# Weight loads onto 128 partitions per transfer, bias2 turned on TensorE, and the first layer ahead of base_up's transposes

## The chip, the cores and the metric

The kernel runs on one core of a Trainium2 chip. The metric is the device time of one launch, in microseconds (us). The engines named below are TensorE (PE, with its weight loads as PEld), VectorE (DVE), ScalarE (ACT), GpSimd (POOL) and SyncE (SP). SP, ACT and POOL issue the transfers between memory and the chip's buffers; the core's sixteen DMA engines carry them.

## The reference

The input `x` has 8 sequences of 1024 tokens with 512 channels. A small net makes low-rank factors from `cond`, a mixer uses them on every token, and an LSTM runs over the mixed tokens.

```
c = layernorm(cond) * gamma + beta
h = gelu(c @ W1 + bias1)
w = h @ W2 + bias2                      # (8, 16384): a1, b1, a2, b2, each (8, 512, 8)
mid = gelu(x @ base_down + (x . a2) . b2)
x = x + x + mid @ base_up^T + a1 . (b1 . mid)
z_t = x_t @ Wx + b + h_{t-1} @ Wh       # LSTM of 512 cells, 1024 steps in a row
x = x + h_t
```

`W2` is 33.5 MB, `Wh` and `Wx` are 4.2 MB each, `W1`, `base_up` and `base_down` 1.05 MB each, `bias2` has 16384 values. Everything is float32 in memory.

## The kernel before

The program is written out by hand, engine by engine, with semaphores. It has two blocks. The first prepares everything that does not depend on `x`; the second runs the 1024 steps. All engines meet between them.

**The first block.** SP issues its transfers in the order in which they are written: `cond`, gamma, beta, `W1`, `base_up`, then `Wh` (lines 206 and 207), then the first two tiles of `W2`. `W2` is cut into 16 tiles of 2 MB (512 rows by 1024 columns), and three buffers hold them, `w2_sb[0]` to `w2_sb[2]`; `W1` and `base_up` stand in the third until they are used. So SP waits for the first layer (`hid_ps`) and base_up's transposes (`bup_ps`), then issues tile 2, then `base_down` (lines 214 and 215), and then one tile of `W2` each time TensorE is done with the tile three before it (lines 216 to 223). POOL issues `Wx` (lines 252 and 253) into the place of `Wh`, when VectorE has split all of `Wh` (`wlo_ok`).

`Wh`, `Wx` and `base_down` are put into lanes: row 128 q + 32 B + p of the matrix goes to partition 32 q + p, block B. `lanes` (line 48) makes four transfers of a matrix, one for each q: 32 partitions, and on each of them four rows.

TensorE (line 400 on) transposes `cond` and `b`, then waits for `base_up` and transposes it (line 414), then transposes the normed `cond` (line 420) and runs the first layer (line 429), four groups of four matmuls into one bank, each group after ScalarE's gelu of the group before. Then it waits for `Wh` and runs the initial state's product (line 439), and then the tiles of `W2` (`tile`, line 446, matmuls in line 454): tile w waits for its load and for VectorE's transpose of tile w-3 (`ad_tr`).

VectorE finds the largest value of `Wh` (line 315), makes scales, waits for `bias2` (line 333), and splits `Wh` into two 16-bit halves in four parts (lines 336 and 340); after each part it takes one tile of `W2`'s product (`take_tile`, line 299: transpose, then the sum with `bias_u`). Then it takes tiles 4 to 7, waits for all of `Wx` (line 360), takes tiles 8 to 11 with a part of `Wx` each, and tiles 12 to 15. `bias2` is loaded by ACT in runs of eight values (line 392).

**The second block.** TensorE, VectorE, ScalarE and GpSimd each run a loop over pairs of 32 steps; TensorE's begins in line 752. Two pieces of the mixer are computed ahead of the loop.

Of the kernel before, what the change touches and what calls it, by code (L numbers as in the profile page):

```python
# [6 lines left out]
ACT = mybir.ActivationFunctionType  # L7
# [6 lines left out]
P = 128  # L14
# [9 lines left out]
def lowrank_mixer_then_lstm(nc, x, cond, base_up, base_down, ln_gamma, ln_beta, W1, bias1,  # L24
# [8 lines left out]
    NB, T, D = x.shape  # L33
    KC = D // P
    G = Wh.shape[1] // D
    R = W2.shape[1] // D // 4
    NG4 = G * D
    TB = 32
    NBLK = T // TB
# [4 lines left out]
    WT = 4 * KC  # L44
# [2 lines left out]

    def lanes(w):

        return [w[P * q:P * (q + 1), :].rearrange("(B p) n -> p B n", p=32) for q in range(KC)]  # L50

    def in_lanes(ap):

# [6 lines left out]
    with ExitStack() as ctx:  # L60
# [3 lines left out]
        def sem(name):  # L64
            return ctx.enter_context(nc.semaphore(name))
# [28 lines left out]
        at = [0]  # L94
# [18 lines left out]
        wx32 = wh32  # L113
        NW = 3
        w2_sb = [take(P, KC, P * R) for _ in range(NW)]
        bup, w1_sb = (w2_sb[2][:, 2 * i:2 * i + 2, :].rearrange("p a (b n) -> p (a b) n", b=2) for i in range(2))
        bias_u = take(P, WT, R)
        ft = take(P, R, 32)
        a2_n = take(P, KC, BR)
        a1_n = take(P, KC, 2, BR)  # L120
        b2_n = take(P, KC, 2, BR)
        a2_t = take(BR, D)
# [26 lines left out]
        ld_wx = sem("ld_wx")  # L149
        ld_bup = sem("ld_bup")  # L150
        ld_bias2 = sem("ld_bias2")
        ld_w2 = [sem(f"ld_w2_{i}") for i in range(NW)]
        ad_ps = sem("ad_ps")
        ad_zero = sem("ad_zero")
# [43 lines left out]
        with nc.Block() as block:  # L198
            @block.sync
            def _(sp):  # L200
                sp.dma_start(cond_sb, cond).then_inc(ld_cond, 16)
                sp.dma_start(gam, ln_gamma.partition_broadcast(NB)).then_inc(ld_small, 16)
                sp.dma_start(bet, ln_beta.partition_broadcast(NB)).then_inc(ld_small, 16)
                sp.dma_start(w1_sb, W1.rearrange("(c p) n -> p c n", p=P)).then_inc(ld_w1, 16)
                sp.dma_start(bup, base_up.rearrange("(c p) n -> p c n", p=P)).then_inc(ld_bup, 16)
                for q, rows in enumerate(lanes(Wh)):
                    sp.dma_start(wh32[32 * q:32 * q + 32], rows).then_inc(ld_wh, 16)
                for i in range(2):
                    sp.dma_start(w2_sb[i], w2_v[i]).then_inc(ld_w2[i], 16)

                sp.wait_ge(hid_ps, KC)
                sp.wait_ge(bup_ps, KC)
                sp.dma_start(w2_sb[2], w2_v[2]).then_inc(ld_w2[2], 16)
                for q, rows in enumerate(lanes(base_down)):
                    sp.dma_start(based[32 * q:32 * q + 32], rows).then_inc(ld_based, 16)
                with sp.Fori(1, WT // NW) as r:
                    for i in range(NW):
                        sp.wait_ge(ad_ps, r * NW + (i + 1 - NW))
                        sp.sem_inc(pace["sp"], 1)
                        sp.dma_start(w2_sb[i], w2_v[bass.ds(r * NW + i, 1)].rearrange("a p c n -> p (a c) n")  # L220
                                     ).then_inc(ld_w2[i], 16)
                sp.wait_ge(ad_ps, WT - NW)
                sp.dma_start(w2_sb[0], w2_v[WT - 1]).then_inc(ld_w2[0], 16)
                for m in range(2):
                    load_x(sp, m, m)

                sp.wait_ge(ld_based, 16 * KC)

            @block.gpsimd
            def _(pool):  # L230
                nc.gpsimd.memset(ident[:], 0.0).then_inc(ident_zero, 1)
                pool.wait_ge(ident_zero, 1)
                nc.gpsimd.affine_select(out=ident[:], in_=ident[:], compare_op=ALU.not_equal, fill=1.0,
                                        base=0, pattern=[[-1, P]], channel_multiplier=1).then_inc(ident_ok, 1)

                nc.gpsimd.memset(own[0:BR], 1.0).then_inc(own_step, 1)
                pool.wait_ge(own_step, 1)
                nc.gpsimd.affine_select(out=own[0:BR], in_=own[0:BR], compare_op=ALU.is_ge, fill=0.0, base=0,
                                        pattern=[[-R, NB], [0, TB]], channel_multiplier=1).then_inc(own_step, 1)
                pool.wait_ge(own_step, 2)  # L240
                nc.gpsimd.affine_select(out=own[0:BR], in_=own[0:BR], compare_op=ALU.is_ge, fill=0.0, base=R - 1,
                                        pattern=[[R, NB], [0, TB]], channel_multiplier=-1).then_inc(own_step, 1)
                pool.wait_ge(own_step, 3)
                pool.dma_start(own[BR:2 * BR], own[0:BR]).then_inc(ld_own, 16)

                pool.wait_ge(wmax_ok, 5)
                nc.gpsimd.partition_all_reduce(wexp, winv, P, RMAX).then_inc(wmax_all, 1)
                pool.wait_ge(ld_own, 16)

                pool.wait_ge(wlo_ok, 2 * KC)  # L250
                pool.wait_ge(h0_ps, 1)
                for q, rows in enumerate(lanes(Wx)):
                    pool.dma_start(wx32[32 * q:32 * q + 32], rows).then_inc(ld_wx, 16)
                pool.wait_ge(ld_wx, 16 * KC)

            @block.vector
            def _(dve):
# [41 lines left out]
                def take_tile(w):  # L299

                    j, q = w // KC, w % KC
                    if w > 0:
                        dve.wait_ge(fac_ok, w + min(w, KC) + max(w - 3 * KC, 0))
                    dve.wait_ge(ad_ps, w + 1)
                    nc.vector.transpose(ft.rearrange("p a b -> p (a b)"), banks[4 + w % NW][:, 0:32 * R]).then_inc(ad_tr, 1)
                    dve.wait_ge(ad_tr, w + 1)
                    for dst in ((a1_n[:, q, 0], a1_n[:, q, 1]), (b1_c[:, q],), (a2_n[:, q],), (b2_n[:, q, 0], b2_n[:, q, 1]))[j]:
                        nc.vector.tensor_tensor(dst.rearrange("p (b r) -> p r b", r=R), ft[:, :, 0:NB],
                                                bias_u[:, w, :].unsqueeze(2).to_broadcast([P, R, NB]),
                                                ALU.add).then_inc(fac_ok, 1)  # L310


# [17 lines left out]
                nc.vector.tensor_scalar(gate_scale[:], wexp, 1.0 / (W_TOP * H_SCALE), None, ALU.mult).then_inc(ws_step, 1)  # L330
                dve.wait_ge(ws_step, 7)

                dve.wait_ge(ld_bias2, 16)
                for kb in range(KC):
                    for lo, hi, sc in ((0, 3 * D, w_scale_h), (3 * D, 4 * D, w_scale)):
                        nc.vector.tensor_scalar(wh_hi[:, kb, lo:hi], wh32[:, kb, lo:hi], sc[:, 0:1], None,
# [45 lines left out]
            @block.scalar  # L382
            def _(act):
                with nc.allow_non_contiguous_dma("512 bias values, once"):
                    act.dma_start(b1_sb, bias1.rearrange("(c p) -> p c", p=P)).then_inc(ld_bias, 16)

                bv = b.rearrange("(u v q h r) -> h u q v r", u=2, v=2, q=KC, h=2)
                for h in range(2):
                    for gp in range(2):
                        act.dma_start(brow[8 * h + 4 * gp:8 * h + 4 * gp + 4, :].rearrange("q (v r) -> q v r", v=2),  # L390
                                      bv[h, gp]).then_inc(ld_bias, 16)
                act.dma_start(bias_u, bias2.rearrange("(w p r) -> p w r", p=P, r=R)).then_inc(ld_bias2, 16)
                act.wait_ge(ln_step, 3)
                nc.scalar.activation(sdev, veps, ACT.Sqrt).then_inc(sdev_ok, 1)
                act.wait_ge(ld_bias, 16 * 5)
                for i in range(KC):
                    act.wait_ge(hid_ps, i + 1)
                    nc.scalar.activation(hidT[:, i, :], banks[0][:, 64 + i * NB:64 + (i + 1) * NB], ACT.Gelu,
                                         bias=b1_sb[:, i:i + 1]).then_inc(hid_ok, 1)
            @block.tensor  # L400
            def _(pe):
# [6 lines left out]
                pe.wait_ge(ld_bias, 16 * 5)  # L408
                nc.tensor.transpose(banks[1][:, 64:64 + NCB], brow, ident[0:NCB, 0:NCB]).then_inc(condT_ps, 1)

                pe.wait_ge(ld_bup, 16)
                for lc in range(KC):
                    for kc in range(KC):
                        mm = nc.tensor.transpose(banks[4 + lc][:, kc * P:(kc + 1) * P], bup[:, kc, lc * P:(lc + 1) * P],
                                                 ident[:])
                    mm.then_inc(bup_ps, 1)

                pe.wait_ge(cn_ok, 1)
                for c in range(KC):
                    mm = nc.tensor.transpose(banks[0][:, c * NB:(c + 1) * NB], cn[:, c * P:(c + 1) * P], ident[0:NB, 0:NB])  # L420
# [2 lines left out]
                pe.wait_ge(cT_ok, 1)  # L423
                pe.wait_ge(ld_w1, 16)
                for i in range(KC):
                    if i:
                        pe.wait_ge(hid_ok, i)
                    for c in range(KC):
                        mm = nc.tensor.matmul(banks[0][:, 64 + i * NB:64 + (i + 1) * NB], w1_sb[:, c, i * P:(i + 1) * P], cT[:, c, :],
                                              start=(c == 0), stop=(c == KC - 1))  # L430
                    mm.then_inc(hid_ps, 1)

                pe.wait_ge(condT_ok, 1)
                pe.wait_ge(ld_wh, 16 * KC)
# [154 lines left out]
        with nc.Block() as block:  # L589
# [67 lines left out]
            def _(pe):  # L657
# [91 lines left out]
                pe.wait_ge(state_ok, 5)  # L749
                pe.wait_ge(h0_in, 1)  # L750

                with nc.Fori(0, NBLK // 2, engines=[mybir.EngineType.PE], hint_back_edge=True) as r:
                    for blk in range(2):
                        n = 2 * r + blk
                        for s in range(TB):
# [235 lines left out]
```

## Time and profile before

| | us |
|---|---|
| time before, median of 3 runs | 4156.32 |
| lowest and highest of the 3 | 4150.59, 4158.80 |
| the profiled execution | 4151.06 |
| its span in the profile | 4149.3 |
| granted clock of TensorE, share of the full one | 0.991 |

The span is the time from the first instruction to the last; the profiled execution's own time has 1.8 us more, which lies around it. Times in rows are counted from the span's start. A row of the timeline says when a group of instructions begins, how long it lasts, the engine, the line, what it writes and reads, and in brackets how long the engine was idle before and what ended that. An `SPq`, `ACTq` or `POOLq` row is the issue of a transfer, not the transfer. Names are the program's: `arena` is the large buffer in which the weights of the first block stand, `bank` is an accumulator bank.

### The profile page before, as it was taken

What the parts mean: (1) busy time and instruction counts of PE and PEld (TensorE: products, weight loads), DVE (VectorE), ACT (ScalarE), POOL (GpSimd) and SP (SyncE); (2) the same over time, 40 slices, a digit from 0 to 9 for tenths busy, and PEclk for the clock granted to TensorE, in tenths of its full rate; (3) what the DMA queues carried; (4) which work ended last, traced back from release to release, by engine and by line L of the source; (5) the groups of instructions that cost most, each with busy time, mean ns of one, the idle gap of its engine ahead of it and who ended that gap; (6) DMA issues with size and microseconds to landing.
All of it is one profiled execution on the core that took longest, in us unless ns stands there. A gap on an engine that the chain in (4) does not pass through costs nothing.

```text
span 4149.3 us, 186212 instructions
## 1 busy us (share of the span) xinstructions
PE 3996.3 (96%) x75725; PEld 3202.8 (77%) x75725; DVE 2731.7 (66%) x14932; ACT 1543.0 (37%) x6815; POOL 474.4 (11%) x1305
## 2 busy tenths in 40 slices
PE   4899999999999999999999999999999999999998
PEld 1477777877777887777787777778777778877776
DVE  3256666666666666666666666666666666666666
ACT  0033333333333433333333333333333333333333
POOL 0101111111111111111111111111111111111111
PEclk7999999999999999999999999999999999999999
DMA  9400000000000000000000000000000000000000
GB/s 289 164 10 8 11 13 14 11 13 13 5 14 13 13 11 13 14 5 14 13 11 13 13 10 9 14 13 10 13 13 6 12 13 13 11 14 13 6 13 18
DMA packets 90918, 93.09 MB, mean 22 GB/s; under 512 B 9625, under 2 KB 79257, under 8 KB 89025
## 3 DMA queue, kind: packets, MB, share of 16 engines
q1 hardware_dynamic: 86800, 76.62, 6.4%
q8 instruction: 612, 10.03, 1.0%
q0 software_dynamic: 608, 4.26, 0.4%
q14 instruction: 258, 2.11, 0.2%
q10 hardware_dynamic: 2640, 0.08, 0.0%
HBM read 63.56 MB, written 17.30 MB: 19 GB/s over the span
## 4 chain that ended last, share of the span: by engine, by line
PE 90%; DVE 5%; issue 1%; ACT 1%; POOL 0%; DVEq 0%; POOLq 0%
PE bank L729 45%; PE bank L716 25%; PE bank L677 6%; PE bank L699 6%; PE bank L741 5%; DVE zt L874 2%; PE bank L682 1%; PE bank L704 1%; DVE z L879 1%; PE bank L665 1%; PE bank L689 1%; DVE parts L886 1%; ACT gt L800 1%; DVE h_st L915 0%; DVE h_st L902 0%
## 5 line engine op out<-in xcount | busy, mean ns | idle before, releaser
L729 PE MATMUL bank<-wh_hi,h_st 128*32 128x256 f16 x32768 | 1867.1, 274 | 51.5 <-DVE h_st L915 51.3
L729 PE MATMUL bank<-wh_lo,h_st 128*32 128x256 f16 x32768 | 1858.1, 273 | 2.0 <-issue 1.7
L874 DVE STREAM_TRANSPOSE zt<-bank 128x256 f32<-128x256 f32 x2048 | 912.5, 446 | 745.1 <-PE bank L729 738.5
L800 ACT ACTIVATE gt<-z 128x64 f32<-128x64 f32 x2048 | 524.9, 256 | 2066.3 <-DVE z L879 1919.6
L716 PE MATMUL bank<-arena,wx_l 128*128 (+1 forms) x4224 | 1191.2, 404 | 5.1 <-issue 3.1
L729 PEld LDWEIGHTS bank<-wh_hi,h_st 128*32 128x32 f16 x32768 | 874.9, 96 | 342.3 <-DVE h_st L915 316.3
L716 PEld LDWEIGHTS bank<-arena,wx_l 128*128 128x128 f32 x4224 | 717.2, 189 | 281.9 <-issue 222.6
L729 PEld LDWEIGHTS bank<-wh_lo,h_st 128*32 128x32 f16 x32768 | 880.4, 97 | 20.8 <-issue 5.7
L641 POOL COPY arena<-hc 128x32 f32 x1024 | 247.0, 241 | 3460.5 <-DVE hc L907 3460.5
L886 DVE SCALAR_TENSOR_TENSOR parts<-gt 128x32 f32<-128x32 f32 x2048 | 393.7, 192 | 242.1 <-ACT gt L800 242.1
L811 ACT ACTIVATE tc<-gt 128x16 f32<-128x16 f32 x2048 | 424.1, 207 | 276.2 <-DVE gt L893 276.2
L879 DVE TENSOR_TENSOR z<-zt 128x64 f32<-128x64 f32 x2048 | 464.6, 227 | 35.2
L902 DVE TENSOR_TENSOR h_st<-os,tc 128x16 f16<-128x16 f32 x2048 | 354.8, 173 | 161.1 <-ACT tc L811 161.1
L805 ACT ACTIVATE os<-gt 128x16 f32<-128x16 f32 x2048 | 442.2, 216 | 32.2
L915 DVE TENSOR_TENSOR h_st<-hc,h_st 128x16 f16<-128x16 f32 x2048 | 358.2, 175 | 34.9
L907 DVE TENSOR_TENSOR hc<-os,tc 128x16 f32<-128x16 f32 x2048 | 345.3, 169 | 0.0
L893 DVE SCALAR_TENSOR_TENSOR gt<-parts 128x16 f32<-128x16 f32 x2048 | 345.2, 169 | 0.0
L793 ACT ACTIVATE arena<-bank,bias_z 128x256 f32<-128x256 f32 x528 | 301.6, 668 | 36.2 <-PE bank L716 36.2
L677 PE MATMUL bank<-arena,based 128*128 128x256 f32 x1088 | 301.5, 380 | 6.5 <-DVE arena L845 6.5
L741 PE MATMUL bank<-ident,arena 128*128 128x128 f32 x2048 | 307.2, 273 | 0.0
L699 PE MATMUL bank<-arena,baseu 128*128 128x256 f32 x1088 | 300.2, 379 | 0.0
L741 PEld LDWEIGHTS bank<-ident,arena 128*128 128x128 f32 x2048 | 256.6, 141 | 51.5
(108 smaller groups left out, 1441.4 us busy)
## 6 DMA issues: line engine op xcount, KB each, us to landing
arena<-in_L_cond_W_dram SPq DMA_DIRECT2D x16, 2048.0 KB, 17.1
arena<-in_x_dram SPq DMA_DIRECT2D x140, 128.0 KB, 3.1
out_dram<-arena SPq DMA_DIRECT2D x264, 64.0 KB, 1.8
arena<-in_L_cond_Wh_dram SPq DMA_DIRECT2D x4, 1024.0 KB, 20.9
arena<-in_L_cond_Wx_dram POOLq DMA_DIRECT2D x4, 1024.0 KB, 21.9
arena<-in_L_cond_W_dram SPq DMA_DIRECT2D x1, 1024.0 KB, 5.8
arena<-in_L_cond_base_up_dram SPq DMA_DIRECT2D x1, 1024.0 KB, 9.9
based<-in_L_cond_base_down_dram SPq DMA_DIRECT2D x4, 256.0 KB, 17.7
```

Source lines behind the costliest of these rows:

```text
L677: nc.tensor.matmul(mix_out(5 + lc)[:, 0:TOK], based[:, term, lc * P:(lc + 1) * P], xT[:, term, :], start=(term == 0), stop=False)
L699: nc.tensor.matmul(mix_out(10 + B)[:, 0:TOK], baseu[:, term, B * P:(B + 1) * P], midT[:, term, :], start=(term == 0), stop=False)
L716: mm = nc.tensor.matmul(proj_bank[i][:, 0:TOK], wx_l[:, kb, 2 * turn + i, :], x2s[:, bass.ds((m & (XS - 1)) * KC + kb, 1), :].rearrange("p ...
L729: mm = nc.tensor.matmul(z_bank[n_half][32 * q:32 * q + 4 * NB, 0:256], h_st[:, parity, kb, :], wh_v[part][:, kb, :, q, 64 * n_half:64 * n_ ...
L741: nc.tensor.matmul(z_bank[half][:, gp * P:(gp + 1) * P], xz[:, buf, 2 * half + gp, pair_at, :], ident[:], start=(gp == 0), stop=True, is_t ...
L800: nc.scalar.activation(gt[half][:, 0:8, :], z[half][:], ACT.Tanh, scale=gate_s).then_inc(gt_ok[half], 1)
L805: nc.scalar.activation(os_[half][:], gt[half][:, 4:6, :], ACT.Copy, bias=0.5 * H_SCALE, scale=0.5 * H_SCALE)
L811: nc.scalar.activation(tc[half][:], cell2[half], ACT.Tanh, scale=0.5).then_inc(tc_ok[half], 1)
L874: nc.vector.transpose(zt[half][:].rearrange("p a b -> p (a b)"), z_bank[half][:, 0:256]).then_inc(zt_ok[half], 1)
L879: nc.vector.tensor_tensor(z[half][:], zt[half][:, :, 2 * NB * par:2 * NB * par + NB], zt[half][:, :, 2 * NB * par + NB:2 * NB * (par + 1)] ...
L886: nc.vector.scalar_tensor_tensor(out=parts[half][:], in0=gt[half][:, 0:4, :], scalar=1.0, in1=gt[half][:, 6:10, :], op0=ALU.add, op1=ALU.m ...
L915: nc.vector.tensor_tensor(h_st[:, 1 - par, ch, hi + NB:hi + 2 * NB], hc[:, par, ch, :], h_st[:, 1 - par, ch, hi:hi + NB], ALU.subtract).th ...
```

## The change

1. `lanes` cuts a matrix the other way. One transfer takes block B of all four q: it writes 128 partitions with one row on each, where it wrote 32 partitions with four rows on each. There are still four transfers of a matrix, with the same bytes, from the same queues. On the memory side a transfer now runs over q (4, outermost), then p (32), then the row.
2. `bias2` is loaded as 16 rows of 1024 values into `bias_w`; TensorE turns it with eight transposes into bank 1, and VectorE copies it from there to `bias_u`, whose two inner dimensions change places.
3. On TensorE the transposes of the normed `cond` and the first layer stand ahead of base_up's transposes. The four groups of the first layer go to banks 4 to 7, so that no group waits for a gelu; base_up's transposes use the same banks afterwards, each after its gelu. ScalarE computes one gelu of eight values early (`warm`).
4. TensorE's loop of the second block is placed so that its first instruction stands at slot 204 of a block of instructions (`head_slot`).

```diff
     def lanes(w):
-        return [w[P * q:P * (q + 1), :].rearrange("(B p) n -> p B n", p=32) for q in range(KC)]
+        return [w.rearrange("(q B p) n -> B q p n", q=KC, p=32)[B] for B in range(KC)]
...
-        bias_u = take(P, WT, R)
+        bias_u = take(P, R, WT)
+        warm = take(NB, 1)
...
-                for q, rows in enumerate(lanes(Wh)):
-                    sp.dma_start(wh32[32 * q:32 * q + 32], rows).then_inc(ld_wh, 16)
+                for B, rows in enumerate(lanes(Wh)):
+                    sp.dma_start(wh32[:, B, :], rows).then_inc(ld_wh, 16)
...
-                for q, rows in enumerate(lanes(base_down)):
-                    sp.dma_start(based[32 * q:32 * q + 32], rows).then_inc(ld_based, 16)
+                for B, rows in enumerate(lanes(base_down)):
+                    sp.dma_start(based[:, B, :], rows).then_inc(ld_based, 16)
...
-                for q, rows in enumerate(lanes(Wx)):
-                    pool.dma_start(wx32[32 * q:32 * q + 32], rows).then_inc(ld_wx, 16)
+                for B, rows in enumerate(lanes(Wx)):
+                    pool.dma_start(wx32[:, B, :], rows).then_inc(ld_wx, 16)
...
-                dve.wait_ge(ld_bias2, 16)
+                dve.wait_ge(bu_ps, 1)
+                nc.vector.tensor_copy(bias_u, banks[1][:, 128:256].rearrange("p (r w) -> p r w", r=R)).then_inc(bu_ok, 1)
+                dve.wait_ge(bu_ok, 1)
...
-                act.dma_start(bias_u, bias2.rearrange("(w p r) -> p w r", p=P, r=R)).then_inc(ld_bias2, 16)
+                act.dma_start(bias_w, bias2.rearrange("(w n) -> w n", w=WT)).then_inc(ld_bias2, 16)
                 act.wait_ge(ln_step, 3)
                 nc.scalar.activation(sdev, veps, ACT.Sqrt).then_inc(sdev_ok, 1)
+                nc.scalar.activation(warm, veps, ACT.Gelu)
...
+                pe.wait_ge(ld_bias2, 16)
+                pe.wait_ge(condT_ok, 1)
+                for r in range(R):
+                    mm = nc.tensor.transpose(banks[1][:, P + WT * r:P + WT * (r + 1)],
+                                             bias_w.rearrange("w (p r) -> w r p", r=R)[:, r], ident[0:WT, 0:WT])
+                mm.then_inc(bu_ps, 1)
                 pe.wait_ge(ld_bup, 16)
                 for lc in range(KC):
+                    pe.wait_ge(hid_ok, lc + 1)
...
-                with nc.Fori(0, NBLK // 2, engines=[mybir.EngineType.PE], hint_back_edge=True) as r:
+                with nc.Fori(0, NBLK // 2, engines=[mybir.EngineType.PE], hint_back_edge=True,
+                             head_slot={mybir.EngineType.PE: 204}) as r:
```

On SP the transfers of the first block stand in this order before (the shape is that of the buffer's side; `in_L_cond_W_dram` is `W1` in line 204 and `W2` from line 209 on):

```order
L204 DMA arena<-in_L_cond_W_dram 128x4x512
L205 DMA arena<-in_L_cond_base_up_dram 128x4x512
L207 DMA arena<-in_L_cond_Wh_dram 32x4x2048 x4
L209 DMA arena<-in_L_cond_W_dram 128x4x1024 x2
L213 DMA arena<-in_L_cond_W_dram 128x4x1024
L215 DMA based<-in_L_cond_base_down_dram 32x4x512 x4
```

And in the changed kernel:

```order
L208 DMA arena<-in_L_cond_W_dram 128x4x512
L209 DMA arena<-in_L_cond_base_up_dram 128x4x512
L211 DMA arena<-in_L_cond_Wh_dram 128x1x2048 x4
L213 DMA arena<-in_L_cond_W_dram 128x4x1024 x2
L217 DMA arena<-in_L_cond_W_dram 128x4x1024
L219 DMA based<-in_L_cond_base_down_dram 128x1x512 x4
```

The order and the counts stay; the shapes of `Wh` and `base_down` change (and so does that of `Wx` on POOL).

On TensorE the first block begins in this way before (`x16` counts instructions of one kind in a row):

```order
L406 MATMUL bank<-ident,arena 128x8 x4
L409 MATMUL bank<-ident,arena 128x16
L414 MATMUL bank<-ident,arena 128x128 x16
L420 MATMUL bank<-ident,arena 128x8 x4
L429 MATMUL bank<-arena 128x8 x16
L439 MATMUL bank<-arena 8x256 x32
```

And in the changed kernel:

```order
L413 MATMUL bank<-ident,arena 128x8 x4
L416 MATMUL bank<-ident,arena 128x16
L420 MATMUL bank<-ident,arena 128x8 x4
L427 MATMUL bank<-arena 128x8 x16
L434 MATMUL bank<-ident,arena 128x16 x8
L441 MATMUL bank<-ident,arena 128x128 x16
L451 MATMUL bank<-arena 8x256 x32
```

The sixteen transposes of `base_up` (128x128) have moved behind the first layer (128x8 x16), and the eight transposes of `bias2` (128x16 x8) stand between the two. The initial state's product (8x256 x32) stays behind all of them.

## Rows read from the trace of the kernel before

**Rows 1.** Page: the span, and its engines' busy time, share, instructions
```profile
span 4149.3 us, 186212 instructions
PE 3996.3 (96%) x75725; PEld 3202.8 (77%) x75725; DVE 2731.7 (66%) x14932; ACT 1543.0 (37%) x6815; POOL 474.4 (11%) x1305
```

**Rows 2.** Busy time by stretch; last columns TensorE's granted clock, DMA share, GB/s
```profile
core 0: us, PE busy (x) PEld busy (x) DVE busy (x) ACT busy (x) POOL busy (x), PEclk, DMA share, GB/s
13.00:32.00 19.00, 9.93 (x50) 9.13 (x49) 4.04 (x8) 2.35 (x5) 0.00 (x0) 0.68 1.02 206
32.00:62.00 30.00, 17.99 (x168) 5.06 (x172) 27.09 (x37) 0.00 (x0) 0.38 (x1) 0.84 1.04 354
62.00:98.00 36.00, 11.10 (x93) 2.53 (x86) 4.08 (x15) 0.00 (x0) 2.36 (x4) 0.69 1.02 285
72.00:88.00 16.00, 0.51 (x8) 0.19 (x12) 0.00 (x0) 0.00 (x0) 0.00 (x0) 0.58 1.02 246
98.00:138.00 40.00, 31.31 (x256) 9.08 (x254) 10.77 (x32) 0.00 (x0) 0.00 (x0) 0.95 1.02 410
```

**Rows 3.** Waits up to 160 us: who waited for whom, us in total, times, longest
```profile
DVE arena L305 <- PE bank L454: 71.3, 13, 20.3
PE bank L454 <- DMA arena<-in_L_cond_W_dram: 48.5, 15, 17.2
...
DVE arena L315 <- DMA arena<-in_L_cond_Wh_dram: 11.8, 1, 11.8
...
DVE wh_hi L336 <- DMA arena<-in_L_cond_bias_dram: 1.4, 1, 1.4
```

**Rows 4.** Timeline of the first block: Wh's arrival, W2 tiles 3 and 15, Wx's issue, the end
```profile
32.59 8.86 DVE L315 TENSOR_REDUCE arena<-arena 128x1 f32<-128x2048 f32 x4 [11.81 <-DMA arena<-in_L_cond_Wh_dram]
...
61.30 3.86 PE L454 MATMUL bank<-arena,hidT 128*8 128x256 f32 x32 [5.73 <-DMA arena<-in_L_cond_W_dram]
...
62.90 2.37 POOL L253 DMA_DIRECT2D arena<-in_L_cond_Wx_dram  x4 [20.73 <-issue]
...
145.95 3.86 PE L454 MATMUL bank<-arena,hidT 128*8 128x256 f32 x32 [3.43 <-DMA arena<-in_L_cond_W_dram]
...
153.60 13.79 POOL L645 MEMSET arena<- 128x8192 f32 x2 [88.33 <-POOLq L198]
```

**Rows 5.** DMA issues up to 260 us: count, KB each, median us from issue to landing
```profile
arena<-in_L_cond_Wh_dram SPq DMA_DIRECT2D x4, 1024.0 KB, 20.9
...
arena<-in_L_cond_base_up_dram SPq DMA_DIRECT2D x1, 1024.0 KB, 9.9
based<-in_L_cond_base_down_dram SPq DMA_DIRECT2D x4, 256.0 KB, 17.7
arena<-in_L_cond_b_dram ACTq DMA_DIRECT2D x4, 2.0 KB
arena<-in_L_cond_bias_dram ACTq DMA_DIRECT2D x1, 64.0 KB, 41.4
arena<-in_L_cond_bias_dram ACTq DMA_DIRECT2D x1, 2.0 KB
arena<-in_cond_dram SPq DMA_DIRECT2D x1, 16.0 KB
```

**Rows 6.** Timeline: base_up's transposes, first layer, issue of W2 tile 2
```profile
12.30 3.67 PE L414 MATMUL bank<-ident,arena 128*128 128x128 f32 x16 [3.71 <-DMA arena<-in_L_cond_base_up_dram]
...
16.78 1.06 PE L429 MATMUL bank<-arena 128*128 128x8 f32 x8 [0.28 <-DVE arena L288]
...
25.66 0.37 SPq L213 DMA_DIRECT2D arena<-in_L_cond_W_dram  x1
...
153.05 0.28 DVE L379 COPY h_z<-bank 128x128 f32<-128x128 f32 x1
```

**Rows 7.** Line 253, the transfers of Wx: from issue to landing
```profile
DMA to landing us min/median/max: 13.4/21.9/30.5
```

**Rows 8.** Waits of TensorE in the whole span: the step's first matmul, line 716
```profile
PE bank L716 <- issue: 3.1, 15, 0.3
```

More of the change, by code:

```diff
@@ L116, in lowrank_mixer_then_lstm @@
         bup, w1_sb = (w2_sb[2][:, 2 * i:2 * i + 2, :].rearrange("p a (b n) -> p (a b) n", b=2) for i in range(2))
-        bias_u = take(P, WT, R)
+        bias_u = take(P, R, WT)
+        warm = take(NB, 1)
         ft = take(P, R, 32)
         a2_n = take(P, KC, BR)
+        bias_w = arena[0:WT, at[0]:at[0] + P * R]
         a1_n = take(P, KC, 2, BR)
@@ L151, in lowrank_mixer_then_lstm @@
         ld_bias2 = sem("ld_bias2")
+        bu_ps = sem("bu_ps")
+        bu_ok = sem("bu_ok")
         ld_w2 = [sem(f"ld_w2_{i}") for i in range(NW)]
@@ L308, in take_tile @@
                         nc.vector.tensor_tensor(dst.rearrange("p (b r) -> p r b", r=R), ft[:, :, 0:NB],
-                                                bias_u[:, w, :].unsqueeze(2).to_broadcast([P, R, NB]),
+                                                bias_u[:, :, w].unsqueeze(2).to_broadcast([P, R, NB]),
                                                 ALU.add).then_inc(fac_ok, 1)
@@ L397, in _ @@
                     act.wait_ge(hid_ps, i + 1)
-                    nc.scalar.activation(hidT[:, i, :], banks[0][:, 64 + i * NB:64 + (i + 1) * NB], ACT.Gelu,
+                    nc.scalar.activation(hidT[:, i, :], banks[4 + i][:, 0:NB], ACT.Gelu,
                                          bias=b1_sb[:, i:i + 1]).then_inc(hid_ok, 1)
@@ L409, in _ @@
                 nc.tensor.transpose(banks[1][:, 64:64 + NCB], brow, ident[0:NCB, 0:NCB]).then_inc(condT_ps, 1)
[L411 to L416, printed above, removed]
                 pe.wait_ge(cn_ok, 1)
@@ L425, in _ @@
                 for i in range(KC):
-                    if i:
-                        pe.wait_ge(hid_ok, i)
                     for c in range(KC):
-                        mm = nc.tensor.matmul(banks[0][:, 64 + i * NB:64 + (i + 1) * NB], w1_sb[:, c, i * P:(i + 1) * P], cT[:, c, :],
+                        mm = nc.tensor.matmul(banks[4 + i][:, 0:NB], w1_sb[:, c, i * P:(i + 1) * P], cT[:, c, :],
                                               start=(c == 0), stop=(c == KC - 1))
                     mm.then_inc(hid_ps, 1)
+                pe.wait_ge(ld_bias2, 16)
[4 more added lines that the diff above has]
+                mm.then_inc(bu_ps, 1)
+                pe.wait_ge(ld_bup, 16)
+                for lc in range(KC):
+                    pe.wait_ge(hid_ok, lc + 1)
+                    for kc in range(KC):
+                        mm = nc.tensor.transpose(banks[4 + lc][:, kc * P:(kc + 1) * P], bup[:, kc, lc * P:(lc + 1) * P],
+                                                 ident[:])
+                    mm.then_inc(bup_ps, 1)
                 pe.wait_ge(condT_ok, 1)
```

## Prediction

> **What bounds the kernel now.** I read the page's span and engines first [rows 1]. TensorE is busy in 96% of 4149.3 us, so the 1024 steps of the second block are bound by TensorE, and almost nothing that the change edits stands there. The edits stand in the first block, which ends when VectorE and GpSimd start the second at 153.60 [rows 4]. So I read that block alone, by stretches [rows 2]. The DMA share is 1.02 to 1.04 in each of them, that is, the sixteen engines always have something under way; yet what they move goes from 206 GB/s while `Wh` travels (13 to 32) over 354 and 285 to 410 GB/s once only `W2` is left (98 to 138). A busy share of 1.0 at half the bytes says that the engines are held up in the transfers, not that they lack work. Then the waits [rows 3]: TensorE waits 48.5 us for `W2`, VectorE 71.3 us for TensorE's products of it and 11.8 us for `Wh`. The timeline shows the order [rows 4]: `Wh` is in at 32.59, `W2`'s tile 3 starts at 61.30 after a wait for its load, and tile 15 at 145.95 after one more. The first block is bound by transfers from end to end; its arithmetic hides beside them.
>
> A check of this: `Wh` follows `base_up`, which is in at 12.30 [rows 6], and 4.19 MB at 206 GB/s take 20.4 us, which gives 32.7; the trace has 32.59. The rate of one DMA engine follows from the same stretches: 410/16 = 25.6 GB/s where nothing is in the way, and 206/16 = 12.9 GB/s while the rows of `Wh` are written, 32 partitions to a transfer.
>
> **Part 1, the loads in lanes.** The bytes, the count and the order of the transfers stay. What changes is the shape, and with it how a transfer is dealt to the sixteen engines. Before, a transfer of `Wh` runs over 32 partitions outermost on both sides. Now the buffer's side runs over 128 partitions, but the memory's side over q, four, outermost, since the rows of different q lie 128 rows apart and q and p can't be one dimension. Does the count of four limit how many engines carry it? The trace has a hint [rows 5]: transfers with 16 or more in their outermost count (`Wh`, `base_up`, `base_down`, `bias2`) have a time from issue to landing; `cond`, over 8 rows, and `b`, over 4, have none. (`bias1`, over 128, has none either, but it counts on the semaphore of `b`.) I take this to mean that the short ones are not dealt to sixteen engines, so that their landing looks different in the records. I choose this reading: a transfer of `Wh` is dealt by q to four engines, the same four each time, 32 rows of 8 KB to each.
>
> The Trainium skill says so outright (page "DMA: Bandwidth & Descriptors", section "Why a DMA increments its semaphore by 16 and not by 1"): a transfer uses the largest number up to 16 that divides the outermost count of both sides, and from SP these are the lowest engines. By it 4 and 128 give four engines, and the sum is the one below; without it, with all sixteen at their full rate, it is that of the first rival.
>
> The sum, then. Each of four engines carries 1.05 MB of `Wh`, from 12.30 on. At 25.6 GB/s that is 41.0 us; at 12.9 GB/s it is 81.5 us. I take 12.9, the rate at which this same matrix moves today into partitions that lie together: now each engine writes 32 neighbouring partitions, and the four walk in step. (The middle of the stretch with `Wx`, 72 to 88, has 246 GB/s [rows 2], 15.4 to an engine; that would be 68.2.) So `Wh` lands at 93.8. Tiles 0 to 2 of `W2` stand behind it in the same queue; the twelve other engines are done with their shares early, but a tile is in only when the four have carried theirs: 2.10 MB at 410 GB/s are 5.12 us a tile, 15.4 us for three, to 109.2. `base_down` comes next, issued behind tile 2: 262 KB to each of the four, 20.4 us at 12.9, to 129.6. Tile 3 is behind it: SP issues it when TensorE is done with tile 0, at about 103, so it waits in the queue and is in at 134.7. Before, it was in at 61.30. The first block is later by **73.4 us** at this point.
>
> VectorE does not set this: from `Wh`'s arrival to the issue of `Wx` it has 62.90 - 32.59 = 30.3 us of work [rows 4], so it would be at the same place at 124, ahead of 134.7. What comes after tile 3 took 153.60 - 61.30 = 92.3 us and was bound by transfers; the same tiles and `Wx` remain. I leave it at 92.3. `Wx` is the open term: POOL issues it, its last transfer landed 30.5 us after an issue [rows 7], so about 95 us. If its four transfers go to different fours of engines, it is carried by all sixteen and costs what it did, or up to 11.0 us less (the 36 us from 62 to 98 moved at 285 where 410 is possible: 36 x (1 - 285/410)). If they all go to the same four at 12.9, it takes 81.5 us instead of some 32.4, and 49.1 more lie ahead of tiles 8 to 11, which VectorE takes only with parts of `Wx`. I take 0, between the two.
>
> **Part 2, bias2.** Removed: VectorE's wait of 1.4 us for it [rows 3] and a transfer of 64 KB in runs of eight values, 41.4 us from issue to landing [rows 5]. Added: eight small transposes on TensorE, of the kind that takes 3.67/16 = 0.23 us at most [rows 6], in its idle time before `Wh`; one copy on VectorE, as L379's 128x128 from a bank, 0.28 us [rows 6]. The wait that goes is behind `Wh`'s arrival and ahead of the split, and what follows waits for `W2` at 61.30 anyway. On the path: 0. If VectorE were the path it would be -1.1. The new waits on VectorE (`bu_ps`) and TensorE (`ld_bias2`) have `base_up`'s transposes, `W2` tile 2's issue and the split behind them; a load over 16 rows is short, and if it took the old 41.4 us, `Wh`'s 93.8 would cover it.
>
> **Part 3, the first layer ahead.** `base_up`'s transposes start at 12.30 and take 3.67, the first layer stands at 16.78 with a gelu between its groups, and SP issues tile 2 at 25.66 [rows 6]. The new order may bring that issue to some 19. It gains nothing: tile 2 is queued behind `Wh` either way. If the waits for the gelus made it later, anything up to 93.8 would be covered. 0; by itself, with `Wh` in at 32.59, the same.
>
> **Part 4, the loop's place.** In all, TensorE waits 3.1 us for instructions at the step's first matmul, 15 times and 0.3 us at most [rows 8]. That is all there is to win: -3.1. What a worse place would cost the trace does not show; 15 turns by 0.3 to 0.5 would be 5 to 8. I take 0.
>
> **Sum.** 4151.06 + 73.4 = 4224.5 us for the profiled execution. The median is 4156.32, 5.3 above that execution, so about 4230.
>
> **The rivals.** *Sixteen engines.* If the transfers are dealt to all sixteen, each now writes partitions from all over the buffer, and the loss of today's stretches may go: 19 us at 206 instead of 410 lose 9.5, 30 us at 354 lose 4.1, 36 us at 285 lose 11.0, together 24.6 us. All of it is on the path, since the block is bound by transfers: 4126.5 for the profiled execution, about 4131 to the median, faster. For it: the full rate in 98 to 138, with 128 partitions to a transfer. Against it: those transfers have 128 outermost on both sides, and these do not. Chance 0.18.
>
> *Four engines that are covered.* The four run at 25.6 GB/s: `Wh` in at 53.3, three tiles 68.7, `base_down` 78.9, tile 3 84.0, which is +22.7; `Wx` gains its 11.0, so +11.7, 4163. For it to come out within 0.2% it must gain some us more, by `bias2` and the loop. Within the forecast's mechanism this is its low end; that it sinks below the bound I give 0.06.
>
> *Slower, by the loop alone.* Sixteen engines, but no gain in rate, and 15 turns of the loop at +0.5: +8, 4159. It decides only if a turn costs more than 0.5. It is in the 0.06.
>
> **How the numbers follow.** The forecast, four engines, has 0.76. Its low end is the covered case, 4163 less the loop's 3.1: 4160. Its high end adds `Wx`'s 49.1: 4151.06 + 73.4 + 49.1 = 4273.6, and 5.3 to the median: 4279. The sixteen engines (0.18) lie outside, so the range from 4160 to 4279 holds close to 8 in 10. About 0.2% (8.3 us) is what a measurement of this kernel can tell from no change. Faster 0.18, same 0.06, slower 0.76.
>
> **What would show it.** Four engines: a DMA share of a quarter or little more while only `Wh` is left, TensorE's product of the first state and VectorE's largest value starting at 53 to 94 instead of 32.6, a wait for `Wh` of 30 to 75 us where there were 11.8, tile 3 at 84 to 135, and the second block starting at about 227 instead of 153.6. Wrong from the first step: `Wh` in at about 23 with the share still near 1 and 410 GB/s; then the second block starts at about 129. The loop is wrong if the second block's length (4149.3 - 153.6 = 3995.7) changes by more than 8 us.

## The result and the profile after

The changed kernel takes 4222.89 us (median of 6 runs, 4218.75 to 4226.49), the kernel before 4155.67 in the same comparison. The ratio is 1.0164, with a 95% interval of 1.0151 to 1.0178: slower by 67 us, where 74 were forecast. The page of the profiled execution:

```profile
span 4220.3 us, 186233 instructions
PE 3996.8 (95%) x75733; PEld 3203.2 (76%) x75733; DVE 2737.5 (65%) x14933; ACT 1543.9 (37%) x6816; POOL 477.2 (11%) x1305
```

TensorE is as busy as before (3996.8 us against 3996.3), in a span that is 71 us longer [rows 1]. All of these lie in the first block, as its timeline shows, against [rows 4]:

```profile
2.94 18.95 SPq L211 DMA_DIRECT2D arena<-in_L_cond_Wh_dram  x4
21.93 24.51 SPq L213 DMA_DIRECT2D arena<-in_L_cond_W_dram  x2
...
67.05 8.86 DVE L319 TENSOR_REDUCE arena<-arena 128x1 f32<-128x2048 f32 x4 [43.66 <-DMA arena<-in_L_cond_Wh_dram]
...
83.00 3.86 PE L466 MATMUL bank<-arena,hidT 128*8 128x256 f32 x32 [2.23 <-DMA arena<-in_L_cond_W_dram]
103.67 3.86 PE L466 MATMUL bank<-arena,hidT 128*8 128x256 f32 x32 [16.80 <-DMA arena<-in_L_cond_W_dram]
150.16 3.86 PE L466 MATMUL bank<-arena,hidT 128*8 128x256 f32 x32 [42.63 <-DMA arena<-in_L_cond_W_dram]
...
217.68 3.86 PE L466 MATMUL bank<-arena,hidT 128*8 128x256 f32 x32 [4.18 <-DMA arena<-in_L_cond_W_dram]
...
96.29 2.90 POOL L257 DMA_DIRECT2D arena<-in_L_cond_Wx_dram  x4 [19.66 <-issue]
225.33 13.79 POOL L657 MEMSET arena<- 128x8192 f32 x2 [126.14 <-POOLq L202]
```

`Wh` is in at 67.05 instead of 32.59. The rows of line 466 are `W2`'s tiles 2, 3, 4 and 15. Tile 3 starts at 103.67 instead of 61.30 (+42.4), and tile 4 only after 42.63 us more of waiting. The second block starts at 225.33 instead of 153.60 (+71.7) and lasts 4220.3 - 225.33 = 3995.0 us, where it lasted 3995.7. The stretches, with the columns of [rows 2]:

```profile
13.00:27.00 14.00, 7.99 (x40) 7.52 (x40) 4.22 (x7) 0.80 (x3) 0.00 (x0) 1.00 0.25 88
27.00:67.00 40.00, 0.00 (x0) 0.00 (x0) 0.00 (x0) 0.00 (x0) 0.00 (x0) 1.00 0.72 191
67.00:104.00 37.00, 17.06 (x164) 4.97 (x168) 27.61 (x38) 0.00 (x0) 3.27 (x5) 0.78 0.66 213
104.00:150.00 46.00, 3.53 (x32) 0.77 (x24) 2.42 (x10) 0.00 (x0) 0.00 (x0) 0.54 1.03 127
150.00:220.00 70.00, 44.78 (x376) 10.49 (x380) 13.58 (x41) 0.00 (x0) 0.00 (x0) 0.87 0.96 304
```

While `Wh` travels alone (13 to 27) the DMA share is 0.25: four engines of sixteen. While `Wx` travels (104 to 150) it is 1.03 again, and yet only 127 GB/s are moved: all sixteen work, at 7.9 GB/s each. `Wh`'s way can be cut where the other twelve engines begin on `W2`:

```profile
13.00:31.00 18.00, 7.99 (x40) 7.52 (x40) 4.22 (x7) 0.80 (x3) 0.00 (x0) 1.00 0.25 92
23.00:31.00 8.00, 0.00 (x0) 0.00 (x0) 0.39 (x1) 0.00 (x0) 0.00 (x0) 1.00 0.25 104
31.00:67.00 36.00, 0.00 (x0) 0.00 (x0) 0.00 (x0) 0.00 (x0) 0.00 (x0) 1.00 0.77 201
```

Alone, the four engines came to 104 GB/s, 26.0 each. By 31 some 1.7 MB of `Wh` were through (92 GB/s for 18 us); the other 2.5 MB took until 67.05, beside `W2`, which is about 17.5 GB/s for each of the four. This is an estimate from these rows. The list of DMA issues up to 300 us, and POOL's queue (packets, MB, share), against [rows 5]:

```profile
q0 software_dynamic: 2144, 4.27, 12.1%
...
arena<-in_L_cond_Wh_dram SPq DMA_DIRECT2D x4, 1024.0 KB
arena<-in_L_cond_Wx_dram POOLq DMA_DIRECT2D x4, 1024.0 KB, 58.3
...
based<-in_L_cond_base_down_dram SPq DMA_DIRECT2D x4, 256.0 KB
...
arena<-in_L_cond_bias_dram ACTq DMA_DIRECT2D x1, 64.0 KB, 5.9
```

`Wh` and `base_down` have lost their time to landing, as `cond` and `b` had none before; `bias2` takes 5.9 us instead of 41.4.

### The profile page after: what moved, and what is told of

Read it like the earlier page. It is cut to its first block, busy times and chain, and to the rows that moved or that the text cites. A ratio compares the mean times of both kernels' runs of the same rounds, so it can differ in the third digit from the quotient of the medians.

```text
span 4220.3 us, 186233 instructions
## 1 busy us (share of the span) xinstructions
PE 3996.8 (95%) x75733; PEld 3203.2 (76%) x75733; DVE 2737.5 (65%) x14933; ACT 1543.9 (37%) x6816; POOL 477.2 (11%) x1305
## 3 DMA queue, kind: packets, MB, share of 16 engines
q0 software_dynamic: 2144, 4.27, 0.9%
## 4 chain that ended last, share of the span: by engine, by line
PE 88%; DVE 5%; issue 1%; ACT 1%; POOL 0%; DVEq 0%; POOLq 0%
PE bank L741 44%; PE bank L728 24%; PE bank L689 6%; PE bank L711 6%; PE bank L753 5%; DVE zt L887 2%; PE bank L694 1%; PE bank L716 1%; DVE z L892 1%; PE bank L677 1%; PE bank L701 1%; DVE parts L899 1%; ACT gt L813 1%; DVE h_st L928 0%; DVE h_st L915 0%
## 5 line engine op out<-in xcount | busy, mean ns | idle before, releaser
L741 PE MATMUL bank<-wh_hi,h_st 128*32 128x256 f16 x32768 | 1867.4, 274 | 44.9 <-DVE h_st L928 44.7
```

The lines of the kernel that those rows point to most:

```text
L741: mm = nc.tensor.matmul(z_bank[n_half][32 * q:32 * q + 4 * NB, 0:256], h_st[:, parity, kb, :], wh_v[part][:, kb, :, q, 64 * n_half:64 * n_ ...
```

## The experiments

Each kernel is compared with runs of the kernel before beside it: 4151.84 us for e1 to e4, 4153.17 for e5 to e8, 4154.15 for e9 to e11, and 4152.91 for e12. A gain or loss in us is against these.

**The loads alone (e1).**

```diff
 # kernel before
-                for q, rows in enumerate(lanes(Wh)):
-                    sp.dma_start(wh32[32 * q:32 * q + 32], rows).then_inc(ld_wh, 16)
+                for B, rows in enumerate(lanes(Wh)):
+                    sp.dma_start(wh32[:, B, :], rows).then_inc(ld_wh, 16)
...
```

`lanes` itself and the loads of `base_down` and `Wx` change with it, as in part 1 of the change.

> The kernel before with part 1 alone (Wh, base_down and Wx by transfers of 128 partitions). Theory: the whole change in time is in these loads, each carried by four DMA engines; so Wh is in at about 67, W2's tile 3 starts at about 104, the second block at about 225, and the time is 4155.7 + 71 = 4227. Rival: the first layer's new place or bias2's new load has a part in it; then this kernel is nearer to the one before, by 5 us or more below 4227.

4226.75, ratio 1.0181 (1.0166 to 1.0197). The whole loss is here. `Wh` was in at 67.70, the second block started at 222.35.

**All but the loads (e2).** The same edit the other way, in the changed kernel.

> The changed kernel with the loads in lanes as they were: parts 2 to 4 alone. Theory: nothing on the path moves, since Wh comes in at 32.6 as before and W2 sets the rest; 4155.7 within 4 us, the second block starts at about 153.6 and lasts 3995 to 3996. Rival: the earlier issue of W2's tile 2 and the wait for bias2 that is gone give some us (4145 to 4151). Second rival: the loop's place costs (over 4160, all of it in the length of the second block).

4152.14, ratio 1.0001 (0.9991 to 1.0010); the second block starts at 154.19 and lasts 3994.6. Parts 2 to 4 together are worth nothing that can be told.

**Wx as before (e3), and Wx alone new (e4).**

```diff
 # changed kernel, e3 (e4 is the reverse, in the kernel before)
...
-                for B, rows in enumerate(lanes(Wx)):
-                    pool.dma_start(wx32[:, B, :], rows).then_inc(ld_wx, 16)
+                for q, rows in enumerate(lanes_q(Wx)):
+                    pool.dma_start(wx32[32 * q:32 * q + 32], rows).then_inc(ld_wx, 16)
```

`lanes_q` is the `lanes` of the kernel before.

> The changed kernel with Wx alone loaded as it was. Theory: two separate losses. Wh and base_down bring tile 3 from 61.3 to 103.7, that is +42.4, and this stays; the rest, from tile 3 to tile 5, where Wx travels, is lost no more. Time 4155.7 + 42.4 = 4198, second block from about 196. Rival (as the prediction had it): Wx costs nothing by its shape, and 4223 stays.

> The kernel before with Wx alone loaded in the new way. Theory: the second of two separate losses, 71.7 - 42.4 = 29.3, by which tile 4 to 5 start later; 4185, and the last transfer of Wx lands about 70 us after its issue instead of 30.5. The DMA share stays near 1 there with 110 to 135 GB/s. Rival: Wx costs nothing by its shape (4156).

With the old `Wx`: 4192.22, ratio 1.0094 (1.0078 to 1.0109), so +40.4, with tile 3 at 105.28. With the new `Wx` alone: 4179.56, ratio 1.0073 (1.0058 to 1.0088), so +27.7. There are two losses, and they add up to 68.1 of the 74.9 that both bring in the first experiment. The second varies: its four runs lie between 4166.22 and 4190.40, and the profiled one is the fastest, with a loss of 14.4. There the last transfer of `Wx` landed 58.2 us after its issue, not about 70, and more moved than the 110 to 135 GB/s that were expected:

```profile
72.00:119.00 47.00, 11.58 (x96) 2.73 (x96) 2.17 (x6) 0.00 (x0) 0.00 (x0) 0.66 1.03 217
```

So the new shape of `Wx` does cost time, but four such transfers side by side do not always bring the rate down to the 127 GB/s of the changed kernel. No slower run of it was profiled, so what differs is open. POOL's queue carries 608 packets with the old `Wx` and 2144 with the new one, for the same 4.26 to 4.27 MB; the 1536 more are 384 to a transfer, 32 for each of twelve engines, which fits a transfer that only four engines carry.

**Sixteen engines for Wh (e5), and two (e7).**

```diff
 # changed kernel, e5
...
+                for B in range(KC):
+                    for q in (0, 2, 1, 3):
+                        sp.dma_start(wh32[32 * q:32 * q + 32, B, :],
+                                     Wh[P * q + 32 * B:P * q + 32 * B + 32, :]).then_inc(ld_wh, 16)
...
 # changed kernel, e7
...
+                for B, rows in enumerate(lanes(Wh)):
+                    for h in range(2):
+                        sp.dma_start(wh32[64 * h:64 * h + 64, B, :], rows[2 * h:2 * h + 2]).then_inc(ld_wh, 16)
...
```

> The changed kernel with Wh in sixteen transfers of 32 partitions, one row on each (outermost count 32 on both sides, blocks in order, q in the order 0, 2, 1, 3). Theory: the outermost count of four deals a transfer to four engines; with 32 it goes to sixteen, so the DMA share from 13 to 27 is near 1 where it is 0.25, and Wh is in at about 33. base_down and Wx keep their four engines; some 40 us of the 71 stay (4195). Rival: what slows Wh is that a partition gets one row a transfer instead of four; then Wh is in at about 67 again, and 4223 stays.

> The changed kernel with Wh in eight transfers, each of one block of two q (64 partitions, outermost count two in memory). Theory: two engines carry each, the same two: a DMA share of about 0.13 from 13 to 27, 2.10 MB to each engine, so Wh is in at 94 at the earliest (25.6 GB/s) and at 121 with the 19.2 GB/s that an engine reached in the changed kernel. Rival: the number of engines doesn't follow the outermost count; Wh is in at 67 or earlier.

The stretch from 13 to 27 and `Wh`'s arrival, with 32 outermost:

```profile
13.00:27.00 14.00, 7.17 (x37) 6.86 (x37) 4.20 (x7) 0.54 (x2) 0.00 (x0) 0.87 1.02 234
...
30.01 8.87 DVE L321 TENSOR_REDUCE arena<-arena 128x1 f32<-128x2048 f32 x4 [7.45 <-DMA arena<-in_L_cond_Wh_dram]
```

and with two:

```profile
13.00:27.00 14.00, 7.79 (x39) 7.32 (x39) 4.22 (x7) 0.62 (x3) 0.00 (x0) 1.00 0.13 37
...
106.77 8.86 DVE L320 TENSOR_REDUCE arena<-arena 128x1 f32<-128x2048 f32 x4 [83.58 <-DMA arena<-in_L_cond_Wh_dram]
```

Outermost counts of 32, 4 and 2 give DMA shares of 1.02, 0.25 and 0.13. A single run of each took 4190.19 (32) and 4266.04 (two). So the number of engines follows the outermost count; with 4 and 2 it is the memory's side that has it, while the buffer's has 128 and 64. The Trainium skill (page "DMA: Bandwidth & Descriptors", section "Why a DMA increments its semaphore by 16 and not by 1") takes the largest number up to 16 that divides the outermost counts of both sides; the traces agree at all three counts. With 32 outermost, one row on each partition is as fast as four were, so it is not the single row that costs.

**128 on both sides (e6).**

```diff
-        return [w.rearrange("(q B p) n -> B q p n", q=KC, p=32)[B] for B in range(KC)]
+        return [w[P * B:P * (B + 1), :] for B in range(KC)]
```

> The changed kernel with each transfer of Wh, Wx and base_down taking 128 rows in a run of the matrix to 128 partitions (outermost count 128 on both sides). The rows stand in other partitions than the computation wants, so it computes with the weights' rows exchanged; the bytes, counts and queues are the same. Theory: the buffer's 128 partitions are no hindrance, the memory's side of four is; Wh is in at 22 to 23 (4.19 MB at 410 GB/s from 12.3 on), the second block starts at about 129, and the time is the first rival's of the prediction, 4131. Rival: 128 partitions with one row each are slow by themselves; over 4190.

```profile
13.00:27.00 14.00, 13.20 (x92) 9.60 (x96) 7.84 (x9) 0.80 (x3) 0.00 (x0) 1.00 1.01 414
32.00:62.00 30.00, 19.30 (x160) 4.42 (x160) 22.62 (x49) 0.00 (x0) 2.71 (x5) 0.94 1.03 409
62.00:98.00 36.00, 20.74 (x176) 4.91 (x180) 7.52 (x22) 0.00 (x0) 0.00 (x0) 0.86 1.02 411
...
126.25 13.79 POOL L657 MEMSET arena<- 128x8192 f32 x2 [71.46 <-POOLq L202]
```

4122.25, ratio 0.9926 (0.9911 to 0.9941). The result is not the reference's, since the rows stand exchanged; only the time counts here. The last columns read 409 to 414 GB/s in these stretches, and the first block ends at 126.25. So 128 partitions to a transfer do win what the first rival said, 27.4 us in the first block for 24.6 forecast, as long as the matrix has 128 outermost as well.

**One transfer of Wx at a time (e11).**

```diff
                     pool.dma_start(wx32[:, B, :], rows).then_inc(ld_wx, 16)
+                    pool.wait_ge(ld_wx, 16 * (B + 1))
```

> The changed kernel, but POOL waits for each transfer of Wx to land before it issues the next, so only four engines carry Wx at a time. Theory: in the changed kernel the four transfers meet in the buffer, since all four go through the same partitions in the same order; alone, each takes 1.05 MB over four engines at 19 to 25.6 GB/s, 10 to 14 us, all four 41 to 57 us instead of 73, and the time falls by 10 to 25 us, to about 4205. Rival: the four transfers don't disturb each other, and one after the other they take as long or longer; 4223 or more.

4243.12, ratio 1.0212 (1.0197 to 1.0228): the expectation fell, and the rival's time held. Each transfer took some 30 us by itself, more than twice what was expected. First the time from issue to landing, then a stretch of two transfers:

```profile
DMA to landing us min/median/max: 27.8/29.9/30.8
...
126.00:188.00 62.00, 21.93 (x184) 5.07 (x176) 2.90 (x8) 0.00 (x0) 1.34 (x2) 0.67 0.94 211
```

211 GB/s go at a share of 0.94, against 127 at 1.03 with four transfers side by side in the changed kernel. That the four hamper each other is not shown by this, as the profiled run of e4 had them side by side at 217. One after the other, four times 30 us are longer than the 73 that all four took together; a transfer's four engines have their share of `W2` to carry beside it. What slows `Wx` stays open.

**Ways to a faster version.** With the old lanes: half of `Wh` from ACT's queue (e8); one row on each partition in sixteen transfers of all three matrices (e10, as in e5), and the same with another order of q (e12).

```diff
 # e8
...
+                for q in (2, 3):
+                    act.dma_start(wh32[32 * q:32 * q + 32], lanes(Wh)[q]).then_inc(ld_wh, 16)
...
 # e10: for q in (0, 2, 1, 3), e12: for q in (0, 1, 2, 3), for Wh, Wx and base_down
```

> Loads in lanes as they were (parts 2 to 4 kept), but q 2 and 3 of Wh are issued by ACT, beside q 0 and 1 from SP. Theory: the 206 GB/s of the old transfers come from engines that write partitions that lie together; transfers to the lower and the upper half of the partitions side by side go up to 410 GB/s, Wh is in at about 23, and 9.5 us are won: 4142. Rival: each engine takes packets from the two queues in turn and meets the same neighbour as before; 206 GB/s, Wh at 33 to 34, 4152.

4149.82, ratio 0.9991 (0.9982 to 1.0001). `Wh` was in at 33.40, not at 23: the rival held.

> Loads in lanes to 32 partitions as before the change (parts 2 to 4 kept), but one row on each partition per transfer, sixteen transfers of each matrix, q in the order 0, 2, 1, 3. Theory: neighbouring engines get out of step when the half of the partitions changes after each row, as Wh alone showed (in at 30.0 instead of 32.6 to 34.4); with Wx and base_down too some 5 us are won, 4147. Rival: for Wx from POOL the order changes nothing and Wh's gain is covered; 4152.

> The kernel with sixteen transfers of 32 partitions and one row each for Wh, Wx and base_down, with q in the order 0, 1, 2, 3 instead of 0, 2, 1, 3. Theory: what was won there (Wh in at 30.0 and 30.5, 4147) comes from changing between the lower and the upper half of the partitions after each row; with two transfers in a row in the same half it shrinks, Wh in at 32 to 34, 4150 to 4152. Rival: one row per partition and transfer is enough; Wh in at 30 to 31 again, 4147.

4146.97, ratio 0.9984 (0.9975 to 0.9993), and 4148.38, ratio 0.9987 (0.9978 to 0.9996), with `Wh` in at 30.49 and 31.32. Single rows win 4.5 to 7.2 us in either order, so the order is not what wins them; what does is open. e10 beats the kernel before by 7.2 us, less than the 0.2% (8.3 us) that the prediction took for the least that can be told, though its interval lies below 1.

The other way keeps 128 on both sides and renames the lanes (e9):

```diff
-        return [w.rearrange("(q B p) n -> B q p n", q=KC, p=32)[B] for B in range(KC)]
+        return [w[P * B:P * (B + 1), :] for B in range(KC)]
...
-        return ap.rearrange("a (q B p) -> a q B p", q=KC, B=KC)
+        return ap.rearrange("a (B q p) -> a q B p", q=KC, B=KC)
...
-        wh_v = [w[:].rearrange("p k (g q c) -> p k g q c", g=G, q=KC) for w in (wh_hi, wh_lo)]
+        wh_v = [w[:].rearrange("p k (g B q c) -> p k g B q c", g=G, B=KC, q=KC) for w in (wh_hi, wh_lo)]
...
```

> The changed kernel with the lanes themselves renamed: channel 128 B + 32 q + p stands on partition 32 q + p, block B, so that 128 rows in a run of Wh, Wx and base_down go to 128 partitions (outermost count 128 on both sides) and the result stays the reference's. The price: x comes and y goes in runs of 128 bytes, sixteen transfers where there were four; TensorE reads Wh's columns in runs of 32 instead of 64. Theory: the first block ends at about 126, as with the rows exchanged, the loops keep their 3995 us, and the time is 4122 to 4130. Rival: the short runs of x or of the columns cost more per block of 32 steps than 0.9 us; 32 of those eat the gain, 4150 or more.

```profile
130.90 13.79 POOL L664 MEMSET arena<- 128x8192 f32 x2 [73.69 <-POOLq L204]
...
4116.07 29.43 SPq L614 DMA_DIRECT2D out_dram<-arena  x48
...
4133.46 0.45 DVE L872 STREAM_TRANSPOSE arena<-arena 128x256 f32<-128x256 f32 x1 [1.88 <-POOL arena L653]
```

4151.43, ratio 0.9993 (0.9984 to 1.0002). The first block is 22.7 us shorter than before, and the rest 23.1 us longer (4149.7 - 130.90 = 4018.8). 12 of these are the end: after VectorE's last transpose at 4133.46 SP still issues a row of short stores, and 16.2 us pass to the end of the span, where the changed kernel has 4.2 (4216.06 to 4220.3). Most of the others stand in the loop: TensorE waits 52.4 us for VectorE's `h_st` where the changed kernel waits 44.7, and 14.7 for instructions where it waits 12.0. The rival's time held. That short runs ate the gain is shown for the 12 us of stores; what lengthened the loop is not.

## The prediction, step by step

The forecast was 4230 in a range of 4160 to 4279, slower by 74; measured were 4222.89 and 67. The mechanism of its first step was right. Two terms of its sum were not, and it is luck that they made up for each other:

- **Four engines by the outermost count:** shown, by the share of 0.25 and by the counts of 32 and 2.
- **Wh's term was too large.** The step took 12.9 GB/s an engine and 81.5 us. It took 67.05 - 12.30 = 54.75 us, which is 19.2 GB/s, between the ends of 41.0 and 81.5. The rate at which sixteen engines wrote 32 partitions was not that of four engines with 32 partitions each: alone these reached 26.0, beside `W2` about 17.5 (an estimate).
- **The three tiles behind it:** 15.4 forecast; tile 2 starts 15.95 after `Wh` is in. **base_down and tile 3:** 25.5 forecast, 103.67 - 83.00 = 20.7 measured. Tile 3 is late by 42.4, not by 73.4.
- **VectorE's path:** 30.3 us from `Wh` to the issue of `Wx`, less the 1.1 for `bias2`; measured 96.29 - 67.05 = 29.2.
- **Wx's term was left out.** The step took 0 between -11.0 and +49.1. From tile 3 to the second block 121.7 us passed for 92.3: +29.4. `Wx` alone shows +27.7 in the median of its four runs. I had reasoned that transfers on different fours of engines cost what they did before; all sixteen were busy (1.03), but at 127 GB/s where 285 went before [rows 2]. Why is open.
- **bias2 and the first layer at 0:** right. VectorE's new copy took 0.29 us, as L379 did [rows 6], and `W2`'s tile 2 was issued at 22.08 in the kernel without the new loads, 3.6 us earlier, for nothing.
- **The loop at 0:** right in the sum (3995.0 for 3995.7), but by two changes that nearly cancel. The waits of TensorE in the whole span, first before, where [rows 8] adds 3.1 us for instructions:

```profile
PE bank L729 <- DVE h_st L915: 51.3, 80, 1.2
PE bank L729 <- issue: 1.7, 5, 0.4
```

and then in the changed kernel:

```profile
PE bank L741 <- DVE h_st L928: 44.7, 80, 1.1
PE bank L741 <- issue: 7.2, 15, 0.8
PE bank L728 <- issue: 4.8, 16, 1.7
```

The waits for instructions rose from 4.8 to 12.0 us, and the wait for `h_st` fell from 51.3 to 44.7. Both go with part 4: e1 and e4, without `head_slot`, have 51.8 and 51.0 for `h_st` and 4.5 and 5.0 for instructions; e2 and e3, with it, have 43.7 and 44.0, and 12.6 and 13.6. Parts 2 and 3 came with it in these kernels, but stand in the first block.

The sum at the start of the second block, 73.4 forecast and 71.7 measured, is nearer than its parts: 31.0 too much up to tile 3, 29.4 too little behind it.

The low end of the range, 4160, is a sum for the profiled execution; the 5.3 us to the median, which the high end has, were left out of it. It decides nothing here.

## What to carry to other kernels

Here a transfer with 32 or 128 outermost on both sides went over sixteen engines, and one whose memory side began with four or two over that many. So a cut that fills the 128 partitions of a buffer loses time if the matrix's side begins with a count of four. A busy share near 1 with half the bytes, and a share of 0.25 with a full queue, are two different faults, and one column of the windows beside the other tells them apart. And one slow transfer in a queue delays what stands behind it, first on the engines that both need, and here in the issue too, so its price is read at the arrival of what stands behind it.

## What was not expected of the hardware

- SP was held in the issue itself: the four transfers of `Wh` took 18.95 us to issue and the next two of `W2` 24.51, where all six had taken 4.5 before. So the other twelve engines were not ahead with `W2` from the start, as the prediction had it, but idle until about 31 (share 0.25). Even so they were done with their shares when `Wh` was in, since tiles 0 to 2 then took the 15.95 us that were forecast as 15.4. With two engines, the eight transfers of `Wh` took 58.92 us to issue.
- Four transfers from POOL side by side, with `W2` beside them, kept sixteen engines busy at 7.9 GB/s each in the changed kernel, less than the 12.9 of the old lanes and the 25.6 with 128 on both sides. Whether they meet in the same partitions was not shown; one at a time each busy engine moved 211/16/0.94 = 14.0, and in the profiled run of e4 four side by side left 217/16 = 13.6.
